# A graph attention layer with a routed feed-forward: every row through all eight experts, or rows sorted by expert and run in tiles

### What does this kernel compute?

```python
x = x + gnn(layernorm(x), edge_index)     # x: 6250 x 256; 100,000 edges, sorted by dst
x = x + ffn(layernorm(x))                 # tokens = layernorm(x)

def gnn(x, ...):                          # 4 heads of 64
    h = einsum('ni,hid->nhd', x, W)
    e = leaky_relu(h[src] . a_src + h[dst] . a_dst)
    alpha = exp(e - segment_max(e, dst))
    msg = alpha / segment_sum(alpha, dst) * h[src]
    return segment_sum(msg, dst).reshape(N, 256) @ W_out

def ffn(tokens, ...):                     # 8 experts, the best 2 of each row
    probs = softmax(tokens @ router_w.T)
    rw, re = top_k(probs, 2)
    combine = zeros(N, 8).at[rows, re].set(rw / rw.sum(-1))
    out = tokens
    for e in range(8):
        h = gelu(tokens @ w1[e] + b1[e])
        out = out + combine[:, e:e+1] * (h @ w2[e] + b2[e])
    return out
```

### Which lines change?

The eight expert passes over every group are replaced. Rows go to memory by expert, are taken from there in tiles of 128 rows that all belong to one expert, and the two results of each row are gathered back. The groups form ten phases (seven of two groups, three of one). In each group, VectorE and TensorE work out a place for every pair of row and expert by counting, and GpSimd writes the normalised rows there with two indirect DMAs per block. At the end of a phase VectorE makes a table of its tiles: where a tile's rows begin, and which expert's weights it uses. The number of tiles depends on shapes alone, 19 for a phase of two groups, 13 for one group of three blocks and 11 for the last of two blocks, 170 in all. A tile is loaded by SyncE's queue, transposed on TensorE, copied by ScalarE, multiplied by its expert's two layers in plain fp32 (VectorE first copies the first layer's weights to a fixed place, the second layer's are read in place), and stored to memory. In the first six phases a tile starts every 5 slots, in the seventh every 3, and in the last three every 2. GpSimd gathers the two results of each row with two indirect DMAs per block, and VectorE adds them with their weights. The router's product is also plain fp32 now. The diff is cut to its core.

```diff
+    PHASES = [2, 2, 2, 2, 2, 2, 2, 1, 1, 1]
+    NPH = len(PHASES)
...
+    PAIRS = 2 * Q
+    ntile = [(PAIRS * nb + NE * (P - 1)) // P for nb in nblk]
+    TMAX = max(ntile)
+    first_tile = [sum(ntile[:i]) for i in range(NPH + 1)]
+    NFT = first_tile[NPH]
+    span = [nb * Q + P for nb in nblk]
...
+    blocks_to = lambda g: min(NB, (g + 1) * GB)
+
     table = internal("table", (N, ROW))
+    xbuck = internal("xbuck", (region[NPH], D))
+    obuck = [internal(f"obuck{i}", (ntile[i] * P, D)) for i in range(NPH)]
...
+        b1_sb = sb("b1_sb", [P, NE * KC])
+        b2_sb = sb("b2_sb", [P, NE * D])
+        rw_sb = sb("rw_sb", [P, KC, NE])
         eps_sb = sb("eps_sb", [P, 1])
...
+            STEP = [5] * 6 + [3] + [2] * (NPH - 7)
+            turn_at, gelu_at, out_at = {}, {}, {}
+            tile_ph = []
+            at = 0
+            for ph in range(NPH):
+                at = max(at, 16 * (START + 3 * g_last[ph]) + 6)
+                for j in range(ntile[ph]):
...
+                    g_ = at + 2
...
+            loads_in, stores_in = by(turn_at, -5), by(out_at, 3)
...
+                    def load_tile(t):
+                        ph = tile_ph[t]
+                        if t >= 3:
+                            sp.wait_ge(S["xt"], t - 2)
+                        row = loads(ENG.SP, ftab[0:1, ph % 2, 0, t - first_tile[ph]:t - first_tile[ph] + 1], region[NPH] - P)[0]
+                        sp.dma_start(xg[:, t % 3, :], xbuck[bass.ds(row, P), :]).then_inc(xl[t % 3], 16)
+
+                    def store_tile(t):
+                        ph = tile_ph[t]
+                        sp.wait_ge(S["og"], t + 1)
+                        j = t - first_tile[ph]
+                        sp.dma_start(obuck[ph][j * P:(j + 1) * P, :], og[:, t % 3, :]).then_inc(ost[t % 3], 16)
...
+                    def scatter(g):
+
+                        pool.wait_ge(S["pos"], 2 * (g + 1))
+                        pool.wait_ge(S["xk"], NC_(g))
+                        for i in range(size(g)):
+                            for a in range(2):
+                                j = g * GB + i
+                                pool.indirect_dma_start(out=xbuck[:, :], out_offset=bass.IndirectOffsetOnAxis(ap=posI[0:Q, a, j:j + 1], axis=0),
+                                                        in_=xn[0:Q, i, :], in_offset=None).then_inc(sct, 16)
+
+                    def results(j):
+
...
+                            pool.wait_ge(S["cb"], 2 * (j - 1))
+                        for a in range(2):
+                            pool.indirect_dma_start(out=fin[0:Q, j % 2, a, :], out_offset=None, in_=obuck[ph][:, :],
+                                                    in_offset=bass.IndirectOffsetOnAxis(ap=posO[0:Q, a, j:j + 1], axis=0)).then_inc(cg[j % 2], 16)
+
                     for it in range(-RING, LAST):
...
+                        p, s0 = place(it)
+                        for k in range(BT):
+                            if p is not None and p + 1 < GROUPS:
+                                if s0 + k == 22:
                                     deviations(p + 1)
-                            if it + RING < NBAT:
-                                gathers(it + RING, q)
+                                elif s0 + k == 41:
+                                    scatter(p + 1)
+                            for j in fetch_in.get(it * BT + k, []):
+                                results(j)
+                            if k % 4 == 3 and it + RING < NBAT:
+                                gathers(it + RING, k // 4)
...
-                    def accumulate(g, e, i):
-                        u = g % 2
-                        o = ob0 if i != 1 else ob1
...
-                        v.scalar_tensor_tensor(y[0:Q, u, i, :], o[0:Q, 0:D], cmb[0:Q, u, i, e:e + 1], y[0:Q, u, i, :],
-                                               ALU.mult, ALU.add).then_inc(S["ya"], 1)
...
+                                             run[0:Q, :].unsqueeze(1).to_broadcast([Q, n, NE]), ALU.add))
+                        link(v.tensor_tensor(place2[0:Q, :, 0:n, :], hot[0:Q, :, c:c + n, :],
+                                             place1[0:Q, 0:n, :].unsqueeze(1).to_broadcast([Q, 2, n, NE]), ALU.mult))
+                        link(v.tensor_reduce(posf[0:Q, :, c:c + n], place2[0:Q, :, 0:n, :], AX, ALU.add))
+                        v.tensor_copy(posI[0:Q, :, g * GB:g * GB + n], posf[0:Q, :, c:c + n]).then_inc(S["pos"], 1)
+                        v.tensor_tensor(run[:, :], run[:, :], ob1[:, n * NE:(n + 1) * NE], ALU.add).then_inc(S["pos"], 1)
+                        dve.wait_ge(S["pos"], 2 * (g + 1))
+
+                    def tiles_table(ph):
...
+                        dve.wait_ge(ld_ffn, FFN_LOADS)
+                        if t >= 2:
+                            dve.wait_ge(S["h1"], t - 1)
+                        v.tensor_copy(w1_now[:, t % 2, :], w1_sb[:, bass.ds(first_at[t], KC * D)]).then_inc(S["w1x"], 1)
+
+                    def result(t):
+
+                        if t >= 3:
+                            dve.wait_ge(ost[t % 3], 16 * (t // 3))
+                        dve.wait_ge(S["y2"], t + 1)
+                        v.tensor_tensor(og[:, t % 3, :], ob0[:, t % 2 * D:(t % 2 + 1) * D], b2_sb[:, bass.ds(bias_at[t], D)], ALU.add).then_inc(S["og"], 1)
+
+                    def both(j):
+
+                        row = acc[0:Q, j, 0:D]
+                        dve.wait_ge(cg[j % 2], 32 * (j // 2 + 1))
+                        dve.wait_ge(S["yi"], j // GB + 1)
+                        for a in range(2):
+                            v.scalar_tensor_tensor(row, fin[0:Q, j % 2, a, :], wall[0:Q, j, a:a + 1], row, ALU.mult, ALU.add).then_inc(S["cb"], 1)
+                            dve.wait_ge(S["cb"], 2 * j + a + 1)
 
                     def prepare(g, s):
...
-                    def exact(out_, lhs, rhs):
-                        terms = [(lo, hi2) for (_, lo), (hi2, _) in zip(lhs, rhs)]
-                        terms += [(hi, lo2) for (hi, _), (_, lo2) in zip(lhs, rhs)]
-                        terms += [(hi, hi2) for (hi, _), (hi2, _) in zip(lhs, rhs)]
-                        for j, (a, b_) in enumerate(terms):
-                            t = T.matmul(out_, a, b_, start=j == 0, stop=j == len(terms) - 1)
-                        return t
...
-                    def hidden(g, e, f):
-                        u, w = g % 2, size(g) * Q + size(g) * Q % 2
...
-                        fs = slice(f * P, (f + 1) * P)
-                        exact(hbank[f][:, 0:w], [(w1h[:, e, k, fs], w1l[:, e, k, fs]) for k in range(KC)],
-                              [(xTh[:, u, k, 0:w], xTl[:, u, k, 0:w]) for k in range(KC)]).then_inc(S["h1"], 1)
...
-                    def output(g, e, i):
-                        last = size(g) - 1
...
-                            if e == 1:
-                                pe.wait_ge(S["yd"], TC(g, len(parts(g)) - 1))
-                        else:
-                            pe.wait_ge(S["ya"], YC(g, e, 0))
-                        o = ob0 if i != 1 else ob1
...
+                    def turn_rows(t):
+                        b = hbank[t % 2]
+                        pe.wait_ge(xl[t % 3], 16 * (t // 3 + 1))
+                        if t >= 2:
+                            pe.wait_ge(S["gl"], 2 * (t - 1))
+                        for k in range(KC):
+                            m = T.transpose(b[:, k * P:(k + 1) * P], xg[:, t % 3, k * P:(k + 1) * P], ident[:])
+                        m.then_inc(S["xt"], 1)
...
+                    def hidden(t):
+                        b, w = hbank[t % 2], w1_now[:, t % 2, :].rearrange("p (k n) -> p k n", k=KC)
+                        pe.wait_ge(S["w1x"], t + 1)
+                        pe.wait_ge(S["xc"], t + 1)
+                        for f in range(KC):
+                            for k in range(KC):
+                                m = T.matmul(b[:, D + f * P:D + (f + 1) * P], w[:, k, f * P:(f + 1) * P], xT[:, t % 2, k * P:(k + 1) * P],
+                                             start=k == 0, stop=k == KC - 1)
+                        m.then_inc(S["h1"], 1)
+
+                    def output(t):
+                        w = w2_sb[:, bass.ds(weights_at[t], KC * D)].rearrange("p (k n) -> p k n", k=KC)
+                        pe.wait_ge(ld_ffn, FFN_LOADS)
+                        pe.wait_ge(S["gl"], 2 * (t + 1))
+                        if t >= 1:
+                            pe.wait_ge(S["og"], t)
+                        for f in range(KC):
+                            m = T.matmul(ob0[:, t % 2 * D:(t % 2 + 1) * D], hT[:, t % 2, f * P:(f + 1) * P], w[:, f, :], start=f == 0, stop=f == KC - 1)
+                        m.then_inc(S["y2"], 1)
...
+                    def rows_turned(t):
+                        act.wait_ge(S["xt"], t + 1)
+                        if t >= 2:
+                            act.wait_ge(S["h1"], t - 1)
```

(88 more changed lines are left out.)

395 lines of the change are left out of this document (191 added, 204 removed).

### What does the profiler show before the change?

One profiled execution on the slowest core, in us unless ns is written; L12 is line 12 of the kernel. 1 busy time (PEld: TensorE's weight loads), 2 busy tenths in 40 slices (PEclk: granted clock), 3 DMA queues, 4 the chain that ended last, 5 costly groups with the idle time before them and its releaser, 6 DMA issues.

```text
span 1749.6 us, 29581 instructions
## 1 busy us (share of the span) xinstructions
PE 1480.9 (85%) x7327; PEld 1164.9 (67%) x7327; DVE 1104.2 (63%) x3031; ACT 961.3 (55%) x2496; POOL 833.7 (48%) x886
## 2 busy tenths in 40 slices
PE   5731766779898989898999899989899989998998
PEld 4620433457776777777777677777777777777887
DVE  6422644657776667776767676767676767676543
ACT  3520544546665656666656565656566656665632
POOL 1246656555554555555555455545455545550000
PEclk9865666769999999999999999989999989999999
DMA  9363443333333333333333333333333333352000
GB/s 214 96 182 91 109 150 99 111 96 103 100 105 97 104 96 111 100 108 102 107 102 107 96 106 98 105 95 107 94 108 102 108 93 107 102 103 50 1 16 16
DMA packets 89788, 174.83 MB, mean 100 GB/s; under 512 B 22455, under 2 KB 56049, under 8 KB 89593
## 3 DMA queue, kind: packets, MB, share of 16 engines
q0 software_dynamic: 40448, 111.89, 24.3%
q1 hardware_dynamic: 48071, 60.77, 11.6%
q10 hardware_dynamic: 1106, 0.27, 0.1%
HBM read 159.24 MB, written 14.43 MB: 99 GB/s over the span
## 4 chain that ended last, share of the span: by engine, by line
PE 50%; issue 14%; DVE 12%; ACT 8%; another core or an unknown queue 5%; ACTq 3%; POOL 1%; DMA 0%; DVEq 0%; POOLq 0%
PE agg_ps L1111 17%; PE ob L1180 11%; PE hb L1135 10%; ACT acc L1302 4%; DVE ring L846 3%; PE kbank L1071 3%; PE ob L1211 2%; ACT agg_ps L1305 2%; ACTq L654 2%; PE ob L1135 2%; PE ob L1246 1%; DVE agg_ps L839 1%; DVE y L981 1%; PE kbank L1079 1%
## 5 line engine op out<-in xcount | busy, mean ns | idle before, releaser
L737 POOL DMA_INDIRECT ring<-table,srcE x832 | 801.7, 964 | 685.1 <-PE agg_ps L1111 414.3
L1111 PE MATMUL agg_ps<-ring,oh 128*128 128x260 f32 x1664 | 581.3, 441 | 84.4 <-DVE agg_ps L839 32.9
L1302 ACT COPY acc<-agg_ps x831 | 307.0, 369 | 293.9 <-PE agg_ps L1111 181.0
L1180 PE MATMUL ob<-w_sb,hT 128*125 128x256 f32 x1600 | 413.5, 382 | 4.7 <-issue 3.3
L1111 PEld LDWEIGHTS agg_ps<-ring,oh 128*128 128x128 f32 x1664 | 296.1, 204 | 167.7 <-issue 141.0
L1305 ACT COPY agg_ps<-zc 128x260 f32 x832 | 314.7, 378 | 102.9 <-PE agg_ps L1111 3.9
L1180 PEld LDWEIGHTS ob<-w_sb,hT 128*125 128x125 f32 x1600 | 300.4, 190 | 57.3 <-issue 11.0
L846 DVE TENSOR_TENSOR ring<-ring,kbank 128x1024 f32<-128x1024 f32 x208 | 244.6, 1216 | 80.1 <-ACT ring L1324 60.7
L1334 ACT ACTIVATE hT<-hb,b_sb 128x375 f32<-128x375 f32 (+1 forms) x272 | 154.1, 567 | 216.1 <-PE hb L1135 163.8
L783 DVE TENSOR_TENSOR oh<-kbank,relE 128x512 f32<-128x512 f32 x208 | 141.8, 682 | 182.8 <-PE kbank L1071 106.6
L981 DVE SCALAR_TENSOR_TENSOR y<-ob,cmb,y 125x256 f32<-125x256 f32 x400 | 190.7, 477 | 84.5 <-PE ob L1180 72.4
(11 more groups left out here) (271 smaller groups left out, 1420.0 us busy)
## 6 DMA issues: line engine op xcount, KB each, us to landing
OT<-relb_d SPq DMA_DIRECT2D x52, 512.0 KB
ring<-table,srcE POOLq DMA_INDIRECT x832
y<-in_x_dram SPq DMA_DIRECT2D x50, 125.0 KB
out_dram<-y SPq DMA_DIRECT2D x50, 125.0 KB
table<-hrow SPq DMA_DIRECT2D x25, 227.5 KB
acc<-in_x_dram SPq DMA_DIRECT2D x2, 1568.0 KB
acc<-in_L_ffn_w_dram SPq DMA_DIRECT2D x1, 2048.0 KB
w_sb<-in_L_ffn_w_dram SPq DMA_DIRECT2D x1, 2048.0 KB
```

The lines of the kernel that those rows point to most:

```text
L737: pool.indirect_dma_start(out=rings[b % RING][:, k, :], out_offset=None, in_=table[:, :], in_offset=bass.IndirectOffsetOnAxis(ap=srcE[:, t ...
L1111: T.matmul(aggf[:, bass.ds(half["at"][k % 8], ROW)], oh[:, (4 * b + q) % OHQ, k % 4, :], rings[b % RING][:, k, :], start=False, stop=True, ...
L1180: t = T.matmul(o[0:Q, 0:D], hT[:, e % 2, f, cols], w2_sb[:, e, f, :], start=f == 0, stop=f == KC - 1)
L1302: A.copy(accf[:, bass.ds(half["to"][k % 8], ROW)], aggf[:, bass.ds(half["from"][k % 8], ROW)]).then_inc(S["ev"], 1)
```

### How long did it take before?

| | before |
|---|---|
| median of 3 runs | 1757.47 us (1744.97 to 1759.37) |
| the profiled execution | 1751.42 us, span 1749.6 us |
| mean granted TensorE clock | 0.916 |
| PE busy | 1480.9 us (85%), 7327 instructions |
| DVE busy | 1104.2 us (63%), 3031 instructions |
| ACT busy | 961.3 us (55%), 2496 instructions |
| POOL busy | 833.7 us (48%), 886 instructions |
| DMA | 174.83 MB, mean 100 GB/s |
| the chain that ended last | PE 50%, issue 14%, DVE 12%, ACT 8% of the span |

### What was predicted before the run?

TensorE was taken to bound the stretch of edges and experts; afterwards no engine alone, but handshakes between engines. 1757 - 200 (middle) - 15 (tail) gave about 1543 us; predicted 1545 us, range 1440 to 1680.

### Faster or slower?

The edit cost 21.8% of the run time.

| | before | after |
|---|---|---|
| median | 1747.52 us (10 runs, 1743.55 to 1759.37) | 2128.20 us (10 runs, 2120.33 to 2141.18) |
| ratio | 1 | 1.218, 95% interval 1.214 to 1.222 |
| span of the profiled execution | 1749.6 us | 2127.1 us |
| last slot of edges done at | 1658 us | 1952 us |
| from there to the end | 92 us | 175 us |

The change made the kernel slower by 22%. The times of slots are read from the trace by ScalarE's clear of the PSUM bank, which happens once per slot; from slot 128 (381 to 385 us in both) to slot 832, 704 slots take 299 us more. The other 83 us of the loss came behind the edges.

A forecast was written before the change was run, and what follows sets the result against it.

The forecast's parts named there:

- 200 us gained in the middle: Between 400 us and the end of the edges: 0.3 us saved on each of about 665 slots, 200 us.
- 15 us behind the edges: After the edges: about 160 us of TensorE-filled time becomes perhaps 145 with 24 short tiles, a gain of 15 us.
- TensorE bounds the stretch where edges and experts run together: From 500 to 900 us: TensorE busy 365 of 400 us at clock 0.99, GpSimd 217, so TensorE sets the time.
- 1.5 us was forecast at 0.9: Edge slots after the change: 1.61 us with edges only at clock 0.60, so 1.5 us expected near 0.9.
- 0.57 us of TensorE and 0.24 us of GpSimd per slot: Added per slot: 19 tiles of about 2.9 us in 96 slots; 24 more indirect DMAs at 0.963 us each on GpSimd.
- Its sum for TensorE's work: Per tile: two transposes, eight fp32 matmul instructions at 0.197 us, four of the second layer at 0.26, about 2.9 us.
- the one for VectorE: Per slot: VectorE loses 0.24 us of accumulation, gains about as much in copies of weights and results, stays near 1.2.
- TensorE falls to about 1.1 us per slot: Middle stretch: from 1.65 us busy, some 1.1 us of expert passes removed and 0.57 us of tiles added.
- The rival in the forecast: Middle: clock granted 0.6, TensorE's 1.1 us become 1.8; tail 30 us longer; about 1790 us. Slower by over 1%: 0.08.
- GpSimd needs 1.20 us per slot: Edge slots: with 24 more indirect DMAs per 96 slots at 0.963 us each, GpSimd becomes the fullest engine.
- The tail: After the edges: about 160 us, TensorE busy 92 of 100; then perhaps 145 with 24 short tiles, preparation, scatter and gather.
- The count of slots: Between 400 us and the end of the edges: about 665 slots, each expected to save 0.3 us.

### Why was the prediction wrong?

The forecast was 1545 us, from 200 us gained in the middle and 15 us behind the edges. The kernel took 2128 us. In what follows a slot is the work on one tile of 128 edges, and a batch is 16 slots.

**The step that failed first: "TensorE bounds the stretch where edges and experts run together".** It was read from a busy share of 91% at full clock, against 54% for GpSimd. It does not hold. With all expert passes left out of the kernel before, a batch took 27.7 us instead of 29.1, and the kernel 1622 us instead of 1748. In the profiled executions, 74 us of the difference lie before the end of the edges and 56 behind it. So the eight passes over all rows, for which TensorE was busy for about 1.1 us of a slot as forecast, were worth 74 us of the edge stretch. The rest of them lay in gaps that the edges' loop has anyway. A change that cuts the pairs of row and expert from 50,000 to 21,760 (170 tiles of 128) could not gain 200 us there, whatever it added.

**What bounds it instead.** A batch of edges goes through some ten steps that alternate between TensorE, VectorE and ScalarE, in static order. With the expert passes left out, no engine was busy for more than 73% of the middle, GpSimd and ScalarE waited for TensorE, and TensorE and VectorE for each other. The forecast's own rows pointed there: with edges alone the slot took 1.61 us, at 34.5 us of TensorE work in 50. This was put down to the clock of 0.60, and 1.5 us was forecast at 0.9. No run bears that out: without expert passes and with one filler matmul (work without use) per slot, the clock in the middle rose from 0.67 to 0.87 and a batch took 28.0 us, 1.75 us per slot. The filler's own work is in that, so the slot at 0.9 with nothing added was not measured.

**The main cause of the loss.** What the change removes was worth about 126 us, and what it adds costs 506 us: the kernel before takes 1748 us with its expert passes and 1622 without, the changed kernel 2128. Two runs of the changed kernel split the 506. With all tile work left out (load, transpose, copy, weight copy and first layer, gelu, second layer, result, store) it took 1885 us instead of 2128: 243 us. With the tile work kept and padding, scatter, tile loads, stores and gathers left out, it took 1962 us: 166 us. Loads and stores of tiles are in both. The forecast priced these additions by busy time alone, 0.57 us of TensorE and 0.24 us of GpSimd per slot, and let them delay the edges by nothing. Its sum for TensorE's work was near (2.9 us per tile, against 3.2 us on the page of the changed kernel, 244.9, 227.6 and 75.3 us over 170 tiles), and so was the one for VectorE; yet a batch went from 29.1 to 36.3 us.

How the tile work delays the edges is seen in the trace, but no run isolates it. Each of a tile's steps stands in the same in-order stream as the edges. At one tile, VectorE waited 3.68 us ahead of the weight copy, TensorE 5.86 us for that copy, and ScalarE 4.56 us for TensorE, with the edges of these slots behind all three. Over the kernel, TensorE stood idle for 290 us ahead of its three steps of a tile (135.5, 108.0 and 46.7 us, the last almost all behind the edges). Register loads and the weight copy make up 91 us: with fixed addresses and no copy the kernel took 2038 us. With a tile's steps placed further apart it took 2101 us, only 27 us less.

**"TensorE falls to about 1.1 us per slot".** It was busy for 72% of a slot of 2.27 us (16 of them in 36.3 us), 1.6 us, in part since the clock fell to 0.78; at that clock 1.1 us would be 1.4 (an estimate). The rival in the forecast, that the clock falls in the gaps and makes the kernel slower, 1790 us, named the right side and a true symptom, but not the main cause. With one filler matmul per slot the clock came back to 0.91, and the batch stayed at 36.3 us, the filler's own work included. And without any expert layer on either side, at clocks of 0.65 and 0.67, the changed kernel's batch takes 32.7 us and that of the kernel before 27.7.

**"GpSimd needs 1.20 us per slot".** This was sized by the busy time of an indirect DMA. The timeline shows 0.30 us of issue ahead of each:

```profile
1141.52 0.95 POOL L830 DMA_INDIRECT ring<-table,srcE  x1 [0.30 <-issue]
```

so an edge gather takes 1.25 us and one of the new DMAs about 1.5 us, 1.6 us per slot in all. In the measured slot of 2.27 us it still had time to spare, but it left no room for the slot of 1.5 us.

**The tail, "about 160 us" before and "perhaps 145" after.** From the end of the edges it was 92 us before and 175 us after. The parts of the last two phases stand one behind another: TensorE waited 25.6 and 20.2 us for the first tile after the places were counted. With the tile work left out, the tail is 91 us. The count of slots was off too: 697 lie behind 400 us, not 665, which by the forecast's 0.3 us each would have made it 209 us and not 200.

**What stays open.** The memory part was not split. At seven places of the changed kernel without tile work, SyncE took 13 to 16 us to issue eight padding DMAs and VectorE waited for 11 to 12 us beside it, but no kernel without the padding alone was run. Some 97 us of the 506 were taken out by neither run. How much of the 381 us the clock alone is worth, and how much of the loop over the edges is latency of semaphores and how much its steps, was not measured either.

### What carries over to other kernels?

A busy share of 90% is no proof that an engine sets the time: in-order streams also look full when slack is filled with other work. Look for a stage of the same kernel where that work is missing (here the batches ahead of the first expert pass, 27.7 us in the mean of batches 3 to 7 against 29.1 later) before pricing its removal. Replacing a large block of dense work by many small tiles is not priced by its products alone: here TensorE's work per tile came out near its forecast, and the kernel was 583 us above it. Count the waits per tile in every engine's stream, registers loaded from a table included, and add them to the slot unless the trace shows room for them.

### What did the runs show of the hardware?

- Register loads from a table in SBUF took 0.25 us each on VectorE (85.2 us for 340); in the stretch shown, the engine's 3.68 us of idle time ahead of a weight copy hold two such loads.
- An indirect DMA cost GpSimd 1.25 us from start to start where its busy time says 0.95 us.
- TensorE's granted clock, a mean of stretches at 1.2 and at 2.4 GHz, went from 0.78 to 0.91 by one added matmul per slot, at the same time per batch.
- Eight DMAs with addresses from registers, issued one behind another by SyncE, took 4.0 to 13.3 us in the changed kernel and up to 16.0 us in the one without tile work, and SyncE's next fetch stood behind them.
